# Five stages of 128 to 256 rows in place of two passes of 512, with no look-ups by matmul

## The diff under test

The 1024 rows go through five stages of 128, 128, 256, 256 and 256 rows, with the same 31 steps of four duos in each. A PSUM buffer of two banks holds one duo of 512 columns before; after, it holds two duos of 256 columns or four of 128 (a unit), and VectorE multiplies a unit at once. All vectors are gathered, and nothing is compared or looked up. In most steps a product tile now holds halves (32 columns) of four pairs with the same first field, and the partners lie in `quarters`, which ScalarE writes in four copies of 32 partitions per couple; the second half is another duo of the step. TensorE sums both halves of a step with a window of four columns of ones. The remaining pairs stay whole, with `special` copied from `xs`. `prod` is one buffer that all stages share. All weights are loaded once per stage, five times in all. `FOLDED` is empty, so the function `fold` is never called. The last layers of the first 512 rows run in the fourth stage.

```diff
 PAIRS = FIELDS * (FIELDS - 1) // 2
 P = 128
 COLS = 512
-PASSES = BATCH // COLS
-CHUNKS = COLS // P
+HALVES = BATCH // COLS
+CHUNKS = BATCH // P
 COUPLES = FIELDS // 2
 GROUPS = FIELDS // 4
+PARTNERS = 4
+PART = EMBED // 2
 QUAD = 4
-BLOCK = 16
+STEP = 4
+BLOCK = 8
 H1, H2 = 512, 256
 PS_BUFS = 3
-RING = 7
-BATCHES = (3, 3, 3, 3, 2, 2)
-LAG = 2
-W_DUOS = 4
+RING = 28 * COLS
 W_RING = 8
-ROWS_RING = 8
-SPECIAL_RING = 3
-LOOKED_UP = (0, 2, 4)
-COUPLE_AT = ((0, 0, 0, 1, 5, 9, 14, 20, 28, 36, 42, 54, 64, 74, 92, 100),
-             (-18, -12, -6, 0, 4, 9, 14, 20, 28, 36, 42, 54, 64, 74, 92, 106))
-MLP_LOADED_AT = 14
-K_ROWS, K_TILES = 125, 8
+ROWS_RING = 24
+XS_RING = 24
+Q_RING = 3
+SPECIALS = 3
 MLP_GROUPS = 7
-MLP_AT = (10, 16, 22, 32, 48, 60, 68)
...
+STAGES = ((0, 128, 8, 4), (128, 128, 8, 4), (256, 256, 4, 3), (512, 256, 4, 3), (768, 256, 4, 3))
+LAST = len(STAGES) - 1
+FIRST_AT = (0, 0, 0, 0, 1, 1, 3, 4, 6, 7, 9, 11, 14, 16, 19, 22)
+NEXT_AT = (-8, -6, -5, -4, -2, -1, 1, 3, 5, 6, 8, 9, 12, 14, 18, 21)
+SWAPPED_AT = {3: 2, 16: 13, 30: 27}
+MLP_STAGE, MLP_AT = 3, (7, 11, 15, 16, 19, 20, 22)
+DENSE_LOADED_AT, MLP_LOADED_AT = 10, 66
+FOLDED = ((), (), (), (), ())
+def all_steps():
+    def halves(i, g, part):
+        return i, [(4 * g + n, PART * part, PART) for n in range(PARTNERS)]
+    def whole(i, lower, upper):
+        return i, [(lower, 0, EMBED), (upper, 0, EMBED)]
+    steps, plain, left = [], [], None
     for g in range(GROUPS):
         a, b, c, d = range(4 * g, 4 * g + 4)
...
+        for i in range(0, a, 4):
+            steps.append([(halves(k, g, part), halves(k + 1, g, part), ("fold", g, part))
+                          for k in (i, i + 2) for part in range(2)])
         if g % 2 == 0:
...
+            plain.append((whole(c, b, d), whole(b, a, d), ("special", g, None)))
+            left = whole(a, c, d)
         else:
...
+            plain.append((whole(a, c, b), whole(d, a, c), ("special", g, None)))
+            plain.append((left, whole(b, c, d), ("cross", 2 * g - 1, 2 * g + 1)))
+        if len(plain) >= STEP:
+            steps.append(plain[:STEP])
+            plain = plain[STEP:]
+    return steps
+STEPS_OF = all_steps()
+STEPS = len(STEPS_OF)
+BLOCKS = -(-STEPS // BLOCK)
+def is_fold(k):
+    return STEPS_OF[k][0][2][0] == "fold"
...
+def parts(s):
+    return COLS // STAGES[s][1]
+def units_before(s, k=0):
+    return sum(STEPS * STEP // parts(t) for t in range(s)) + (k * STEP // parts(s) if k else 0)
+def place(s, duo, n):
+    unit, part = divmod(duo, parts(s))
+    return (2 * unit + n) * parts(s) + part
...
+PROD_AT = prod_places()
+def all_sums():
+    found = {}
+    for s, (_, cols, batch, lag) in enumerate(STAGES):
+        for first in range(0, STEPS, batch):
+            last = min(first + batch, STEPS) - 1
+            at = (s, last + lag)
+            if at[1] >= STEPS and s < LAST:
+                at = (s + 1, -(-(last + lag - STEPS + 1) * cols // STAGES[s + 1][1]) - 1)
+            found.setdefault(at, []).extend((s, k) for k in range(first, last + 1))
+    return found
+SUMS = all_sums()
+def couples_at(s, k):
+    return [(t, j) for t in range(len(STAGES)) for j in range(COUPLES)
+            if STEPS * t + (NEXT_AT if t else FIRST_AT)[j] == STEPS * s + k]
+def first_chunk(s, j):
+    start, cols = STAGES[s][:2]
+    return (start * COUPLES + cols * j) // P
+def columns(s):
+    return slice(STAGES[s][0], STAGES[s][0] + STAGES[s][1])
...
+        rows = sb("rows", [P, ROWS_RING, 2 * EMBED])
+        xs = sb("xs", [P, XS_RING, COLS])
+        quarters = sb("quarters", [P, Q_RING, 2, COLS])
+        special = sb("special", [P, SPECIALS, 2, COLS])
+        weights = sb("weights", [P, W_RING, STEP * P])
+        prod = sb("prod", [P, RING])
+        zs = sb("zs", [P, BLOCKS, BATCH])
+        dense = sb("dense", [P, BATCH])
...
         @block.sync
         def _(sp):
             sp.dma_start(idx[:], ids).then_inc(ids_loaded, 16)
...
+            for b in range(len(STAGES) * STEPS):
                 if b >= W_RING:
...
+                    sp.wait_ge(products, units_before(*divmod(b - W_RING + 1, STEPS)))
+                sp.dma_start(weights[:, b % W_RING, :], wtiles[b % STEPS]).then_inc(weights_loaded[b % W_RING], 16)
                 if b == 0:
                     sp.dma_start(ident[:], eye).then_inc(consts_loaded, 16)
                     sp.dma_start(window[:], ones).then_inc(consts_loaded, 16)
...
+                    sp.dma_start(window4[:], ones4).then_inc(consts_loaded, 16)
+                if b == DENSE_LOADED_AT:
+                    sp.dma_start(dense[:], dense_rows).then_inc(dense_loaded, 16)
                 if b == MLP_LOADED_AT:
...
                     for to, of in ((wt1, wtop1), (wt2, wtop2), (wt3, wtop3), (b1, btop1), (b2, btop2)):
                         sp.dma_start(to[:], of).then_inc(mlp_loaded, 16)
...
         @block.gpsimd
         def _(pool):
             pool.wait_ge(ids_loaded, 16)
...
+            for s in range(len(STAGES)):
                 for j in range(COUPLES):
...
+                    first, chunks = first_chunk(s, j), STAGES[s][1] // P
+                    used = sum(first_chunk(t, k) < first + chunks - ROWS_RING
+                               for t in range(len(STAGES)) for k in range(COUPLES))
                     if used > 0:
                         pool.wait_ge(transposed, used)
...
+                    for c in range(first, first + chunks):
                         for f in range(2):
...
                             pool.indirect_dma_start(
...
+                                rows[:, c % ROWS_RING, f * EMBED:(f + 1) * EMBED], None, tables[2 * j + f],
+                                bass.IndirectOffsetOnAxis(ap=idx[:, 2 * c + f:2 * c + f + 1].bitcast(u32), axis=0),
+                            ).then_inc(gathered[s][j], 16)
         @block.scalar
         def _(act):
...
+            def copy_couple(s, j):
+                n, cols = COUPLES * s + j, STAGES[s][1]
+                act.wait_ge(transposed, n + 1)
+                if n >= XS_RING:
+                    act.wait_ge(drained, units_before((n - XS_RING) // COUPLES + 1))
+                nc.scalar.activation(xs[:, x_slot(s, j), 0:cols], tps[:, 0:cols], ACT.Copy).then_inc(x_ready, 1)
+                g = j // 2
+                if g == 0:
+                    return
+                past, of = divmod((GROUPS - 1) * s + g - 1 - Q_RING, GROUPS - 1)
+                if past >= 0:
+                    act.wait_ge(drained, units_before(past, last_of_group(of + 1) + 1))
+                to = quarters[:, ((GROUPS - 1) * s + g - 1) % Q_RING, :, 0:cols]
                 for f in range(2):
...
+                    at = PART * (2 * (j % 2) + f)
+                    for part in range(2):
+                        of = EMBED * f + PART * part
+                        done = nc.scalar.activation(to[at:at + PART, part, :], tps[of:of + PART, 0:cols], ACT.Copy)
+                done.then_inc(quarters_ready, 1)
+            def copy_specials(s, k):
+                cols = STAGES[s][1]
+                act.wait_ge(x_ready, COUPLES * s + 2 * max(specials_of(k)) + 2)
+                before = [n for n in SWAPPED_AT if n < k]
+                if before:
+                    act.wait_ge(drained, units_before(s, max(before) + 1))
+                elif s:
+                    act.wait_ge(drained, units_before(s - 1, max(SWAPPED_AT) + 1))
+                lower, upper = slice(0, EMBED), slice(EMBED, P)
+                for n, g in enumerate(specials_of(k)):
+                    first, second = xs[:, x_slot(s, 2 * g), 0:cols], xs[:, x_slot(s, 2 * g + 1), 0:cols]
+                    to = special[:, n, :, 0:cols]
+                    if g % 2 == 0:
+                        nc.scalar.activation(to[lower, 0, :], first[upper, :], ACT.Copy)
+                        nc.scalar.activation(to[upper, 0, :], second[upper, :], ACT.Copy)
+                        nc.scalar.activation(to[lower, 1, :], first[lower, :], ACT.Copy)
+                        done = nc.scalar.activation(to[upper, 1, :], second[upper, :], ACT.Copy)
+                    else:
+                        nc.scalar.activation(to[lower, 0, :], second[lower, :], ACT.Copy)
+                        nc.scalar.activation(to[upper, 0, :], first[upper, :], ACT.Copy)
+                        nc.scalar.activation(to[lower, 1, :], first[lower, :], ACT.Copy)
+                        done = nc.scalar.activation(to[upper, 1, :], second[lower, :], ACT.Copy)
                 done.then_inc(special_ready, 1)
...
+            def multiply_unit(s, k, u):
+                number, cols, n = units_before(s, k) + u, STAGES[s][1], parts(s)
                 dve.wait_ge(products, number + 1)
...
+                if u == 0 and PROD_AT[s, k][1]:
+                    dve.wait_ge(summed, PROD_AT[s, k][1])
+                to = products_at(s, k, 2 * n * u, 2 * n)
+                kind, g, part = STEPS_OF[k][n * u][2]
+                if kind == "fold":
```

(181 more changed lines are left out.)

316 lines of the change are left out of this document (54 added, 262 removed).

## The computation

```python
def reference(dense_ctx, ids, tbl_0, ..., L0_rec_w):
    e = jnp.stack([tbl_0[ids[:, 0]], ..., tbl_31[ids[:, 31]]], axis=1)   # 1024 x 32 x 64
    p = e[:, ids_x, :]                                                   # 496 pairs i < j
    q = e[:, ids_y, :]
    pw = jnp.einsum('bpi,pij->bpj', p, L0_rec_w)
    z = jnp.einsum('bpj,bpj->bp', pw, q)
    h = jnp.concatenate([z, dense_ctx], axis=1)                          # 1024 x 512
    h = jnp.maximum(h @ W_top1 + b_top1, 0.0)
    h = jnp.maximum(h @ W_top2 + b_top2, 0.0)
    return h @ W_top3
```

## Baseline

| | |
|---|---|
| median of 3 runs | 460.97 us (457.87 to 462.14) |
| profiled execution: its time, its span | 457.1 us, 455.3 us |
| TensorE busy | 435.4 us (96%) |
| VectorE busy | 305.8 us (67%) |
| ScalarE busy | 68.5 us (15%) |
| GpSimd busy | 227.5 us (50%) |
| granted TensorE clock, mean | 0.996 |
| first gather issued | 5.37 us |
| first product matmul | 28.15 us |
| chain that ended last | TensorE 96%, DMA 2%, issue 1% |
| weights loaded | 62 times 256 KB |

### Its profile

How to read it: one execution, slowest core, us unless ns; L and a number is a source line. 1 busy time by engine, 2 the same in 40 slices (tenths; PEclk the granted TensorE clock), 3 DMA queues, 4 the chain that set the end, 5 groups by cost and what they waited for, 6 DMA issues and landing times.

```text
span 455.3 us, 5772 instructions
## 1 busy us (share of the span) xinstructions
PE 435.4 (96%) x2300; PEld 155.5 (34%) x2300; DVE 305.8 (67%) x298; ACT 68.5 (15%) x117; POOL 227.5 (50%) x236
## 2 busy tenths in 40 slices
PE   0859999999999999999999999999999999999997
PEld 0414333333333333333333333333333333333342
DVE  1766588777879687876876555785747778887500
ACT  0311311121110101113132201210121101010022
POOL 4887777777777777777777777740000000000000
PEclk9998999999999999999999999999999999999999
DMA  4681232733233223332332222221101101000000
GB/s 122 161 243 47 51 73 72 258 72 73 73 74 76 72 73 73 73 72 50 72 76 70 54 50 73 49 68 46 48 23 46 48 24 48 0 1 1 0 0 0
DMA packets 19466, 29.68 MB, mean 65 GB/s; under 512 B 5632, under 2 KB 5888, under 8 KB 19312
## 3 DMA queue, kind: packets, MB, share of 16 engines
q1 hardware_dynamic: 11092, 20.16, 15.1%
q0 software_dynamic: 7424, 7.62, 8.5%
q10 hardware_dynamic: 924, 1.54, 1.1%
HBM read 29.30 MB, written 0.00 MB: 64 GB/s over the span
## 4 chain that ended last, share of the span: by engine, by line
PE 96%; DMA 2%; issue 1%; ACT 0%; ACTq 0%; DVE 0%
PE pbuf L433 52%; PE zacc L450 25%; PE zacc L391 5%; PE tps L414 4%; PE tps L457 3%; PE pbuf L457 3%; DMA numbers<-numbers_d 2%; PE tps L463 2%; PE pbuf L463 2%; PE tps L469 1%; ACTq L257 0%; ACT h2s L305 0%; DVE prod L336 0%; ACT ys L307 0%
## 5 line engine op out<-in xcount | busy, mean ns | idle before, releaser
L355 DVE TENSOR_TENSOR prod<-pbuf,xs 128x1024 f32<-128x1024 f32 x232 | 267.3, 1217 | 93.0 <-PE pbuf L433 93.0
L248 POOL DMA_INDIRECT rows<-tbl_d,idx x232 | 227.3, 980 | 75.3 <-issue 69.8
L433 PE MATMUL pbuf<-xs,weights 64*128 64x512 f32 x992 | 239.5, 613 | 0.0
L433 PEld LDWEIGHTS pbuf<-xs,weights 64*128 64x128 f32 x992 | 87.5, 186 | 133.5 <-issue 77.4
L450 PE MATMUL zacc<-prod,window 128*32 128x512 f32 x992 | 116.0, 597 | 0.0
L450 PEld LDWEIGHTS zacc<-prod,window 128*32 128x32 f32 x992 | 27.5, 109 | 81.5 <-issue 59.4
L271 ACT ACTIVATE xs<-tps 128x512 f32<-128x512 f32 x29 | 17.4, 599 | 217.3 <-PE tps L414 217.3
L355 DVE TENSOR_TENSOR prod<-pbuf,special 128x1024 f32<-128x1024 f32 x16 | 19.5, 1218 | 16.2 <-PE pbuf L433 16.2
L414 PE MATMUL tps<-ident,rows 128*128 128x128 f32 x116 | 19.4, 291 | 5.6 <-issue 5.6
L414 PEld LDWEIGHTS tps<-ident,rows 128*128 128x128 f32 x116 | 12.4, 143 | 29.4 <-issue 29.4
L391 PE MATMUL zacc<-prod,zs 125*64 125x512 f32 x32 | 8.8, 694 | 10.5 <-DVE prod L336 10.5
(11 more groups left out here) (29 smaller groups left out, 73.8 us busy)
## 6 DMA issues: line engine op xcount, KB each, us to landing
weights<-wtiles_d SPq DMA_DIRECT2D x62, 256.0 KB, 2.7
rows<-tbl_d,idx POOLq DMA_INDIRECT x232, 2.5
h1s<-small_ids_d SPq DMA_DIRECT2D x6, 256.0 KB
zs<-tbl_d ACTq DMA_DIRECT2D x6, 250.0 KB
wt<-wtop_d SPq DMA_DIRECT2D x1, 1024.0 KB
dense<-dense_d SPq DMA_DIRECT2D x1, 512.0 KB
wt<-wtop_d SPq DMA_DIRECT2D x1, 512.0 KB
idx<-ids_d SPq DMA_DIRECT2D x1, 128.0 KB, 4.4
```

The lines of the kernel that those rows point to most:

```text
L248: pool.indirect_dma_start(rows[:, j % ROWS_RING, c, f * EMBED:(f + 1) * EMBED], None, tables[2 * j + f], bass.IndirectOffsetOnAxis(ap=idx[ ...
L355: nc.vector.tensor_tensor(prod[:, to:to + 2, :], pbuf[:, at:at + 2, :], q, ALU.mult).then_inc(drained, 1)
L433: done = nc.tensor.matmul(pbuf[:, number % PS_BUFS * 2 + n, :], weights[a:a + EMBED, slot, at], xs[a:a + EMBED, COUPLES * h + i // 2, :], ...
```

## Timing with the edit

Change in run time: +1.1%.

The changed kernel takes 463.35 us (median of 20 runs, 461.15 to 464.27) against 457.37 us before (20 runs, 456.53 to 462.34). The ratio is 1.0107 with a 95% interval of 1.0086 to 1.0128: slower by about 1%. The profiled execution has a span of 461.8 us against 455.3 us.

What follows compares the result with a forecast made beforehand. The prediction took TensorE to bound the kernel, busy for 435.4 of 455.3 us. Its terms summed as 455 - 23 + 31 + 6 + 2 + 10 = 481 us, with a range of 457 to 504 us.

Steps and rivals of the forecast that it cites:

- the largest term: Product matmuls in the two stages of 128 rows: 496 rounds paced by weight loads, about 31 us more.
- the price of short tiles: Tiles of 128 columns in products and sums: weight loads no longer hidden, about 31 us and about 6 us more.
- at 128 columns the load sets the pace: Products in the stages of 128 rows: 0.17 us a round against 0.107 us streaming, 496 rounds, about 31 us more.
- the sums lose 6 us: Sums in the two stages of 128 rows: 248 rounds, a round of four loads taking 0.13 us, about 6 us more.
- twelve more transposes add 2 us: TensorE's transposes: twelve more of them, adding 2 us.
- VectorE's draining of the three PSUM buffers costs about as much again, so no term: Products: TensorE's loss to VectorE's draining stays about equal with runs of eight tiles in 256-row stages; no term.
- TensorE's idle time grows by 10 us, at the start: Start: 8 gathers before products near 18 us, later groups 5 us apart; idle from 20 to about 30 us.
- The look-ups' 23 us: TensorE: the three look-ups removed, 8.8 and 14.2 us of matmuls, 23 us less.
- The strongest way to the other side: 128-column loads stay hidden and gathers keep up: 31, 6 and most of 10 us vanish, about 440 us; faster: chance 0.13.

## Afterwards

### Why the prediction had the direction right and the size wrong

The main cause of the outcome. The change saves 22.9 us of look-up matmuls and spends more than that: +9.8 us of products, +9.0 us of transposes, +10.7 us of waits, the sums and last layers as before. Of the waits, 12.4 us are TensorE's, 14 times, for ScalarE's four copies of each couple into `quarters`, which hold the only PSUM bank for transposes. This decides on which side the change ends. With the same copies taken from `xs`, so that the bank is free after one copy, the kernel took 452.42 us, faster than before (ratio 0.985, 0.978 to 0.992), where the change as made took 463.35 us and is 1.1% slower. Against the kernel before, TensorE then has 7.2 us more of products, 9.2 of transposes, 2.1 of waits and 0.5 less of sums, against the 22.9 us of look-ups. With whole pairs and no quarter copies the kernel took 455.37 us. The halves bring nothing in return here, as nothing is folded.

- **The forecast was 481 us, 24 us above the kernel before, and the change cost about 6 us by the medians** (457.37 to 463.35 us, ratio 1.0107). That 463.35 us lies within the stated range of 457 to 504 us, and that the side is right, is in part luck: the largest term was close to nothing, and the cost that decides the side was not in the sum. The step that failed is the price of short tiles.
- **The step "at 128 columns the load sets the pace", 31 us: wrong.** The prediction took 0.17 us for a round, that is for two product matmuls side by side on the two halves of TensorE's rows, where the columns stream in 0.107 us. TensorE's timeline after, in the first stage (start, duration, what):

```profile
42.16 2.06 PE L480 MATMUL pbuf<-xs,weights 64*128 64x128 f32 x32
44.15 0.33 PE L462 MATMUL tps<-ident,rows 128*128 128x128 f32 x1
...
58.20 1.16 PE L480 MATMUL pbuf<-xs,weights 64*128 64x128 f32 x16
```

A run of 32 records takes 1.99 us until the next starts, a lone one of 16 takes 1.09 (its row at 37.44 us to the sums at 38.53). The second 16, eight rounds of two, thus take 0.90 us: 0.112 us a round against 0.107 of streaming. The loads' rows of the same stage:

```profile
62.33 0.97 PEld L480 LDWEIGHTS pbuf<-xs,weights 64*128 64x128 f32 x16
```

Sixteen loads in 0.97 us are 0.12 us for two. Yet one load's record is as long as before: 191 ns in the mean on the page, 186 ns in the kernel before. So the records of one pair of loads overlap those of the next pair, and their length is not the least time between rounds. In the kernel before a pair is busy for 0.19 us where a round comes only every 0.43 us, so that no two pairs meet there, and I took the length for the spacing. The Trainium skill, TensorE: Matmul & The Clock Gate, section LDWEIGHTS, has a formula that gives 128 / 1.2 ns, an estimate of 107 ns, for a load of 128 columns. The spacing of 0.11 to 0.12 us is near that, the record of 191 ns is not. Its section Part 3, The mechanism, says that loads overlap matmuls in flight where the row group differs. The rows here show loads beside matmuls; that the alternating halves are the reason, no run here shows.
- **The step "the sums lose 6 us", for short rounds held up by their loads: wrong, for the same reason.** Counted from the start of each run of one kind to the start of the next, they take 112.7 us before and 112.6 after.
- **The step "twelve more transposes add 2 us": mis-sized.** They cost 9.0 us. Their number hardly rose (116 records to 128), but they come in 80 runs instead of 29: a lone one keeps TensorE for about 0.26 us (44.15 to 44.41), where in the kernel before, four in a row, they take 0.15 us each (17.5 us for 116 records). Pairs, as in the stages of 256 rows, take 0.37 us.
- **The products rose by 9.8 us, not by 31, and for other reasons.** First, they come in 102 runs instead of 53, and each run costs about 0.2 us to start: 16 records of 128 columns take 1.09 us where the columns stream in 0.85, 16 of 256 columns take 1.93 where they stream in 1.71. Over all runs this is 26.0 us, before 11.6: 14.4 us more. Second, 8.5 us of it come back from long runs. Before, 26 runs of 24 records took 5.78 us each where runs of 16 took 3.63:

```profile
364.42 5.85 PE L433 MATMUL pbuf<-xs,weights 64*128 64x512 f32 x24
...
365.60 6.88 DVE L355 TENSOR_TENSOR prod<-pbuf,xs 128x1024 f32<-128x1024 f32 x6 [1.61 <-PE pbuf L433]
```

The last eight records so take 2.15 us in place of 1.71. VectorE multiplies six double tiles in that time without a pause, 1.15 us each, slower than the 0.85 us in which TensorE streams one, and three PSUM buffers bridge only the start of a run. That cost 11.5 us over the whole kernel before (with one run of 20 records). After, only four runs are long enough, and it costs 3.0 us. Third, slow runs at the start. From 27 to 31 us the windows after show a mean granted clock of 0.57, and 0.50, the lower of its two levels, from 27.3 to 30.6 us:

```profile
27.00:31.00 4.00, 3.86 (x34) 3.57 (x34) 1.45 (x2) 1.35 (x5) 3.09 (x4) 0.57 0.56 190
```

The Trainium skill, the same page, Part 1 on the clock gate, names two levels, 1.2 and 2.4 GHz; the 0.50 agrees. TensorE had idled for 1.75 us just before, waiting for quarters, and for 17.5 us of the first 30 in all. The run of 32 records at 27.45 us takes 3.49 us there, where its like take 1.99 later. Two earlier runs (15.03 and 20.34 us) take 2.01 and 3.62 us where their like take 1.09 and 1.99, although the windows show a granted clock of 1.00 for them; what slowed these two is not shown. The three lose 4.1 us; before, one such run (35.47 us) took 4.64 us instead of 3.63 and lost 1.0. Two single runs of 4.03 in place of 3.65 us make up the other 0.8.
- **The step "VectorE's draining of the three PSUM buffers costs about as much again, so no term": wrong.** It fell from 11.5 to 3.0 us, as just counted. With the sums cut into batches of half the size it was gone: 14 more runs of products cost 2.9 us to start and saved these 3.0.
- **The step "TensorE's idle time grows by 10 us, at the start": right in the sum, wrong in the place.** Waits rose by 10.7 us. But products began at 15.03 us, not near 18, and the waits for gathers are 13.8 us; before, the start and the look-ups cost 16.9 us of waits. So the start got shorter, not longer. With four stages of 256 rows, where the first step needs twice the gathers, TensorE waited 30.2 us for gathers and the kernel took 467.23 us. What grew is the wait for quarters, 12.4 us, which the prediction had no term for, although the diff has it: five copies of the bank where three stood before, and the transposes wait for the last. Half of it, 6.1 us in four waits, came where ScalarE was also late from a row of copies into `special`.
- **The look-ups' 23 us: right**, 22.9 us left TensorE. Where only the look-ups were left away, in the two passes of 512 rows, the kernel got slower: with every couple gathered it took 473.89 us, as its transposes waited 39.3 us for gathers.
- **The strongest way to the other side, loads that stay hidden: it came true and did not do it.** The loads stayed hidden, and after 20 us no transpose waited for a gather any more. The forecast for this case was about 440 us. It still did not end on the faster side, because of the bank; with the bank free the kernel took 452.42 us.

### What to carry to other kernels

When a tile gets smaller, the matmuls may keep their rate, but what runs once per tile on another engine shrinks much less: one ScalarE copy takes 0.60 us at 512 columns, 0.39 at 256 and 0.28 at 128. The five copies of a couple take 1.8 us from start to end at 256 columns and 1.3 at 128, and a unit of products, which stands beside them, 1.1 us in the stages of 128 rows. So look at which copy frees a bank, do that one first, and take the others from SBUF. And the price of a short tile is read from how often its instructions start when packed, not from how long one record is. Each run of a kind has its own price too, here about 0.2 us for products, so count the runs that a change makes.

### What the runs showed of the hardware that was not expected

- Two product matmuls on the two halves of the rows, each with its own weight load, kept up 0.112 us a round at 128 columns (0.107 us of streaming), although a load's record is 0.19 us long; and four sums at 128 columns 0.113 us a round: 128 records, 32 rounds, from 38.53 to 42.16 us.

```profile
38.53 3.70 PE L504 MATMUL zacc<-prod,window 128*32 128x128 f32 x128
```

- Copying 32 partitions costs ScalarE nearly what 128 cost: four copies of 32x256 take 1.52 us, one of 128x256 takes 0.39 us.
- A short idle time at the start can cost twice: it is lost, and the lower clock may be granted behind it. With whole pairs TensorE stood for 2.6 us at 27.7 us, and the mean granted clock was 0.67 from 30 to 40 us. That kernel took 451.75 us in its execution with a mean granted clock of 1.00 and at least 455.26 us in the three at 0.992. Not every such wait did it: with the quarters copied from `xs` TensorE stood for 1.13 and 0.85 us in the same stretch and kept the full clock.
